# A shifted query buffer and wider block transposes in a cross-attention and feed-forward kernel

## The diff under test

The start of `q_full` is moved up by 32 bytes, and 224 more are left free behind it, so that every later buffer moves by 256 bytes in all. And the two 32-column halves of `x` that one step of `turn_x` turned in two instructions are turned in one, of 256 columns a partition in place of 128; 16 instructions stand in place of 32.

```diff
-LINE, QUARTER_LINE = 256, 64
+LINE, QUARTER_LINE, Q_SHIFT = 256, 64, 32
...
         q_full_at = place["next"]
+        place["next"] += Q_SHIFT
         q_full = sb("q_full", [P, PAIRS, ROWS])
+        place["next"] += LINE - Q_SHIFT
         v_at = place["next"]
...
-                        for h in range(KC):
-                            last = nc.vector.transpose(xT[cols, h, :, rows], x[rows, :, h * P + quad * BLOCK:h * P + (quad + 1) * BLOCK])
-                        last.then_inc(x_turned, 1)
+                        both = x[rows].rearrange("p e (h d) -> p h e d", h=KC)
+                        nc.vector.transpose(xT[cols, :, :, rows], both[:, :, :, cols]).then_inc(x_turned, 1)
```

## The computation

```python
def xattn(latents, context):                  # (32,112,256), (32,375,256)
    lat, ctx = layernorm(latents), layernorm(context)
    q = (lat @ Wq).reshape(b, n, 16, 64)...
    k, v = split(ctx @ Wkv)...
    attn = softmax(clip(q @ k.T * 64 ** -0.5, -11, 11))
    return (attn @ v) @ Wo + bo

def ffn(x):                                   # hidden 1024
    h = silu(x @ w1.T * s1) * (x @ w2.T * s2)
    h = gelu(h @ h1.T * t1)
    h = gelu(h @ h2.T * t2)
    return h @ w3.T * s3

x = x + xattn(_layernorm(x), ctx_1024)
return x + ffn(_layernorm(x))
```

## Baseline

| | |
|---|---|
| time, median of 3 | 227.16 us (lowest 227.07) |
| profiled execution, its own time | 226.77 us |
| its span, first to last instruction, slowest core | 224.9 us |
| TensorE busy | 218.0 us, 97% |
| VectorE busy | 176.0 us, 78% |
| ScalarE busy | 111.6 us, 50% |
| granted TensorE clock | 0.996 to 1.000 on all cores |
| chain of waits, by engine | PE 82%, DVE 10%, DMA 4% |
| busy with `q_full` times `keys` | 21.3 us, 768 records |

### Profiler output for the unedited kernel

How to read it: one execution, slowest core, us unless ns; L and a number is a source line. 1 busy time by engine, 2 the same in 40 slices (tenths; PEclk the granted TensorE clock), 3 DMA queues, 4 the chain that set the end, 5 groups by cost and what they waited for, 6 DMA issues and landing times.

```text
span 224.9 us, 5283 instructions; the slowest of 8 cores (223.0 to 224.9 us)
## 1 busy us (share of the span) xinstructions
PE 218.0 (97%) x2148; PEld 198.9 (88%) x2148; DVE 176.0 (78%) x377; ACT 111.6 (50%) x203; POOL 15.2 (7%) x51
## 2 busy tenths in 40 slices
PE   7999999999999999999999999999999999999992
PEld 7878998899899898999898998999999989999991
DVE  4767999999966999949989969964999963299512
ACT  3678888542632745479467597135842122221210
POOL 3000500000640014000000000000000000000000
PEclk9999999999999999999999999999999999999999
DMA  5999977877766777867878500399600000000002
GB/s 103 239 348 299 273 137 150 144 148 147 145 137 197 221 241 200 217 200 152 156 165 181 146 1 3 101 263 310 265 0 0 0 3 0 0 0 3 0 3 83
DMA packets 13018, 30.27 MB, mean 135 GB/s; under 512 B 1408, under 2 KB 3008, under 8 KB 12736
## 3 DMA queue, kind: packets, MB, share of 16 engines
q1 hardware_dynamic: 12704, 29.67, 52.1%
q10 hardware_dynamic: 288, 0.25, 0.3%
HBM read 29.45 MB, written 11.99 MB: 184 GB/s over the span
## 4 chain that ended last, share of the span: by engine, by line
PE 82%; DVE 10%; DMA 4%; SPq 1%; ACT 1%; issue 1%; ACTq 0%
PE banks L921 32%; PE banks L680 30%; PE banks L803 8%; PE banks L772 8%; DMA raw_kv_VL<-in_wkv_VL_dram 4%; DVE wq_lo L1506 2%; PE banks L790 1%; DVE wkv_lo L1500 1%; DVE probs L1358 1%; DVE x_n L1351 1%; DVE x_stats L1335 1%; PE banks L691 1%; DVE sums L1371 1%; DVE folded L1379 1%; DVE xT_lo L1530 1%
## 5 line engine op out<-in xcount | busy, mean ns | idle before, releaser
L1249 ACT ACTIVATE full<-banks,smalls 128x448 f32<-128x448 f32 x16 | 9.9, 634 | 37.4 <-PE banks L921 28.4
L1130 ACT ACTIVATE probs<-banks 128x672 f32<-128x672 f32 x32 | 20.9, 735 | 12.0 <-PE banks L772 12.0
L1390 DVE RECIPROCAL oT<-banks 128x448 f32<-128x448 f32 (+1 forms) x8 | 22.2, 2775 | 1.7 <-PE banks L790 1.7
L921 PE MATMUL banks<-a_hi,ff_early 128*128 128x448 f32 x64 | 23.3, 364 | 0.0
L921 PE MATMUL banks<-a_lo,ff_early 128*128 128x448 f32 x64 | 23.2, 362 | 0.0
L921 PE MATMUL banks<-b_lo,h 128*128 128x448 f32 x64 | 23.2, 362 | 0.0
L921 PE MATMUL banks<-b_hi,h 128*128 128x448 f32 x64 | 23.2, 362 | 0.0
L1085 ACT COPY keys<-banks 128x375 f32<-128x375 f32 x32 | 14.8, 471 | 15.1 <-PE banks L680 15.1
L772 PE MATMUL banks<-q_full,keys 64*64 64x112 f32 x768 | 21.3, 260 | 0.0
L1089 ACT COPY v<-banks 128x512 f32<-128x512 f32 x24 | 14.1, 587 | 13.3 <-PE banks L680 13.2
L772 PEld LDWEIGHTS banks<-q_full,keys 64*64 64x64 f32 x768 | 18.9, 133 | 2.0 <-issue 0.6
(11 more groups left out here) (192 smaller groups left out, 480.6 us busy)
## 6 DMA issues: line engine op xcount, KB each, us to landing
ff_copy<-in_ff_dram SPq DMA_DIRECT2D x44, 256.0 KB, 5.2
ff_early<-ff_copy SPq DMA_DIRECT2D x12, 512.0 KB, 5.0
h<-ff_copy SPq DMA_DIRECT2D x8, 512.0 KB, 10.5
ctx_in<-in_ctx_dram SPq DMA_DIRECT2D x3, 384.0 KB, 14.7
raw_q<-in_wq_dram SPq DMA_DIRECT2D x4, 256.0 KB, 9.5
raw_o<-in_wo_dram SPq DMA_DIRECT2D x1, 1024.0 KB, 14.4
w<-ff_copy SPq DMA_DIRECT2D x1, 1024.0 KB, 16.3
raw_kv_K<-in_wkv_K_dram SPq DMA_DIRECT2D x3, 256.0 KB, 9.4
```

The costliest lines, as they stand in the source:

```text
L921: made = nc.tensor.matmul(ps, w_of(w[:, k, m * P:(m + 1) * P]), x_of(part[i][:, k, cols]), start=first and i == 0, stop=last and i == 1)
L1130: nc.scalar.activation(probs[:, g % PROBS].rearrange("p h c n -> p h (c n)"), banks[0:SP_, first:first + 2, 0:SC * NQ], ACT.Exp).then_inc( ...
L1249: nc.scalar.activation(full[:, m % 2, :], bank((name, m))[:, 0:ROWS], ACT.Gelu, scale=s[:, m:m + 1]).then_inc(act_emptied, 1)
L1390: nc.vector.reciprocal(rden[:, cols], bank(("S", t))[:, cols]).then_inc(rden_ready, 1)
```

## Timing with the edit

The edit hardly moved the run time (-0.42%).

| | before | after |
|---|---|---|
| time, median of 22 executions | 227.00 us | 226.55 us |
| ratio | 1 | 0.9958 (95% interval 0.9940 to 0.9977) |
| span of the profiled execution, slowest core | 224.9 us | 225.1 us |
| VectorE busy | 176.0 us | 175.0 us |
| packets of the instruction queue q14 | 8 | 7 |

The kernel is faster by 0.42%, which is 0.95 us of 227.0. The medians in the table also hold some executions in which one die ran slower; the ratio leaves them out, and so it is the number to use.

A forecast was written before the change was run, and what follows sets the result against it. The prediction took TensorE, busy for 97% of the span, to set the time before and after. Address and wider transposes at 0 us each left the time at 227.1 us; it predicted 227.0 us, with a range of 224.6 to 229.4 us.

The forecast's parts named there:

- the sum: Whole kernel: 0 us for the new address plus 0 us for the wider transposes, so the time stays at 227.1 us.
- The address, 0 us: Score products, eight blocks of about 20.5 us in all: starting the queries 32 bytes further on is worth 0 us.
- blocks paced by their weight loads: Score products: 64 cycles a record match 64 weight columns loaded from the keys, which do not move; 2.56 us a block.
- The rival, 2.9 us: Score products: 448-byte reads touch eight 64-byte pieces, not seven, and pace the block; 2.9 us slower, 230.1 us.
- The opposite one, 1 to 3 us back: Score products: reads of queries and keys collide now and the half step parts them, giving back 1 to 3 us.
- The saving on VectorE, 1 to 2 us: Transposes on VectorE: the fixed part of 16 instructions is saved, at most 4.5 us, likelier 1 to 2 us.
- None of it is on the path. Worth 0 us: VectorE's saving gains 0 us, as it waits 3.8 us for ScalarE before its casts, 4.0 for TensorE before last sums.

## Afterwards

### Why the prediction was right in its outcome and wrong in one step

- **The time.** Forecast was 227.0 us and no change beyond 2%; measured is a ratio of 0.9958 (0.9940 to 0.9977), 0.95 us less. The outcome held, but the gain is clear of the measurement's uncertainty and the sum had 0 for it.
- **The address, 0 us: right.** The four batches started 64 bytes apart in a 256-byte line and their blocks of score products took the same time, so no effect was expected of 32 bytes more. The blocks take 2.56 us before and after, and with the shift alone the kernel ran at 1.0014 (0.9995 to 1.0033). The reason that was given, blocks paced by their weight loads because 26.7 ns a record is 64 cycles at 2.4 GHz, agrees with that but was not tested by itself. The rival, 2.9 us for reads that touch one more piece of 64 bytes, did not show: the blocks would have been longer than 2.56 us. The opposite one, 1 to 3 us back from queries and keys that collided before, did not show either: the blocks are not shorter.
- **The saving on VectorE, 1 to 2 us: slightly too large.** The 32 transposes were busy for 7.9 us and the 16 wider ones for 7.0, so 0.9 us was saved. VectorE waits 4.0 us for TensorE ahead of its last sums, so none of it reached the end, as was said.
- **"None of it is on the path. Worth 0 us": this step failed.** It weighed only how long the instructions run. It did not ask what their number does: here the number of VectorE's instructions decided whether, and when, one more block of them was fetched by DMA.
- **The main cause of the measured outcome.** Before, VectorE's stream was just long enough to call for one more block of instructions at its end, and that 8 KB packet (queue q14 in the profile) moved among the last two stores of the output. It held up the share of each that one DMA engine carries, so that the last store landed 2.4 to 3.2 us after its issue. With 16 instructions fewer the block is not fetched, and the store lands in 1.7 to 1.9 us. The time from the last sum to the end of the span falls from a median of 3.07 to 2.16 us over the cores, 0.9 of the 0.95 us.
- **What shows it.** The wider transposes alone gave the whole gain, 0.9956 (0.9940 to 0.9972). The whole change with 16 memsets of one element, which restore the number of instructions, gave none, 1.0015 (1.0005 to 1.0024), and the packet was back among the stores. And the old kernel with 64 memsets more gave the gain too, 0.9958 (0.9941 to 0.9975): its last packet started at 200.7 to 202.0 us over the cores, some 20 us sooner.

How one packet of 8 KB holds a store up can be read from the traces. Before, the DMAs ran at about 300 GB/s and then at 5 to 26, about the share of one engine in sixteen. On core 2 the 8 KB packet was the only one to move from 221.84 to 222.75 us, and behind it came the last 16 packets of output, one after another. On all 24 cores of the three kernels with the packet among the stores, just two of the 48 parts in which the three stores report their landing came late, the last of them by 0.7 to 1.5 us. On the 24 cores of the others, the last three parts came within 0.1 us. What stays open is why this packet took from 0.31 to 1.67 us to move. The Trainium skill, "DMA: Bandwidth & Descriptors", section "Queues, rings and completion order", says that each DMA engine takes turns between the queues it has work for, a packet at a time, and that row 14 of its queues is kept for the runtime's own work, refills among it. That one engine's share waits behind the 8 KB packet agrees with it; how an engine takes its turns was not tested by a run.

### What to carry to other kernels

- When the time between the last computation and the end of the span is longer than one store takes, look in that stretch for a packet of an instruction queue. Compare the landing time of the last store between cores and kernels: here 1.7 us was the clean value and 2.4 to 3.2 us the disturbed one.
- A change that takes away or adds a few instructions anywhere ahead can move the fetch onto the last transfers or off them. So a difference of some tenths of a per cent between two variants may say nothing of their idea: pad the better one back to the old number of instructions before its idea gets the credit. Where the fetch does fall on the stores, either fewer instructions or some more, in an idle stretch, move it away.

### What the runs showed of the hardware that was not expected

- The two instruction queues move blocks of different sizes, by the page of the kernel before:

```profile
q8 instruction: 18, 0.29, 0.5%
...
q14 instruction: 8, 0.07, 0.1%
```

0.29 MB in 18 packets are 16 KB each, and 0.07 MB in 8 packets are about 8 KB; the records of the single packets have 16384 and 8192 bytes. The Trainium skill, "Runtime: NRT & Kernel Launch", section "Terms", has the engines' instruction memory refilled in blocks of 16 KiB. The trace agrees for q8; for q14, the queue that followed VectorE's number of instructions here, it shows half of that.

- A late instruction fetch may also have stopped TensorE outright. The slowest core of the profiled execution after (core 6) stood still for 2.04 us in the middle of a block of score products, waiting for nothing that the profile shows. TensorE by time, start us, us, on that core:

```profile
103.27 1.32 PE L774 MATMUL banks<-q_full,keys 64*64 64x112 f32 x40
106.63 0.60 PE L774 MATMUL banks<-q_full,keys 64*64 64x112 f32 x12 [2.04 <-issue]
```

and on core 7 of the same execution:

```profile
102.31 2.29 PE L774 MATMUL banks<-q_full,keys 64*64 64x112 f32 x84
104.53 0.50 PE L682 MATMUL banks<-wkv_hi,ctxT_hi 128*128 128x512 f32 x1
```

On core 6 the ninth q8 packet ran from 104.48 to 105.44 us, and TensorE stood from 104.59 to 106.63; on core 7, only 0.2 us ahead in its work by then, that packet started at 100.24, and on the other 46 cores at 97.7 to 101.8. The late packet and the stop lie together, in one of the 48 core traces of the six kernels, so the link is read and not tested. The stop is why the span of the profiled execution, 225.1 us, shows nothing of the gain: the other seven cores took 222.0 to 223.2 us, where before all eight took 223.0 to 224.9.
